# The float16 split of the early chunks is moved from layer 0 into layer 1 of a two-layer masked convolution

### Which function is being tuned?

```python
def conv(x, weight):                      # depthwise, 6 x 11 taps, per channel
    mask = tril(ones(H, W))               # H = W = 2048
    y = conv_general_dilated(where(mask, x, 0), weight, padding=((5, 0), (5, 5)), feature_group_count=16)
    return where(mask, y, 0)

def _gn(v):                               # 8 groups of 2 channels, over channels, H and W
    return (v - mean) / sqrt(var + 1e-5)

x = x + conv(_gn(x), L0_conv_weight)      # x: (1, 16, 2048, 2048), float32
x = x + conv(_gn(x), L1_conv_weight)
```

### What does the change do?

- An early chunk is scaled, corrected and masked in place in `store`, and only then the shifted x is added to it there, by one VectorE instruction that also sums it; ScalarE squares it. Its high and low parts are made in layer 1 (two chunks after each of the first 11 steps), by ScalarE and VectorE. The high part for statistics is no longer needed: the sum comes from the addition.
- The room of a shifted x is free once it is added, not once it is split. Upper copies: four when the room is first reused, then one at every odd chunk up to 8.
- Layer 1 takes `q` 0 to 4 of both channels first, then the early chunks. The tiny matmul of layer 1 writes into a spare corner of the bank of the second step.
- While x is loaded, ScalarE sums four of the 16 upper pieces in place of VectorE, eight upper pieces are loaded after the lower ones, and two early convolutions, not three, come after the tiny matmul of layer 0.

```diff
...
 LATE = [(ch, q) for ch in range(CPG) for q in range(FE)]
 NP0 = len(LATE)
-STATS_BEFORE = 3
+STATS_BEFORE = 2
 
...
 NOUT = NBIG - CPG + 1
 UP_LAST = 2
+UPS_AFTER_LOWS = 8
+UPS_SUMMED = (7, 9, 11, 13)
 
...
     late, ups = list(LATE), list(range(NUP))
     rest = []
-    while late or ups:
-        if late:
-            rest.append((LOW, late.pop(0)))
-        for _ in range(2 if len(ups) > 2 * len(late) else 1):
-            if ups:
-                rest.append((UP, ups.pop(0)))
+    while late:
+        rest.append((LOW, late.pop(0)))
+        if len(ups) > UPS_AFTER_LOWS:
+            rest.append((UP, ups.pop(0)))
+    rest += [(UP, n) for n in ups]
     rest, last = [i for i in rest if i[0] == LOW or i[1] < NUP - UP_LAST], [(UP, n) for n in range(NUP - UP_LAST, NUP)]
...
 UNITS = ([("early", k) for k in range(6)] + [("masks",)] + [("early", k) for k in range(6, NE - STATS_BEFORE)] + [("stats0",)]
          + [("early", k) for k in range(NE - STATS_BEFORE, NE)] + [("step0", s) for s in range(NS0)]
-         + [("step1", s) for s in range(AHEAD)] + [("stats1",)] + [("step1", s) for s in range(AHEAD, NS1)])
+         + [("step1", s) for s in range(NS1)])
 
...
 
 PLAN0 = """
-    whxABlurshrlyzvhcdrolikhYZpflgphefpfplggefhoepfilpfpfhkglgoheepilfpfhkgoliepfphkglgoeiefppgkgoeioefp
-    ikgkfgeppgepeppofipppfgkgeofiegkoeifkgfoeifgkfogeiegkfefgege
+    whxABlruhsrlyzohvcdilkhYZpplfhpfppgoglifffpphkglggohffilppphkgoglifffhkglggohppilffgogkippokikffgpgp
+    pfpgpoifpppgkfgofifgkgfogifgkofigkoik
     """.replace(" ", "").replace("\n", "")
 
-UPPER_B = 8
+UPPER_FIRST, UPPER_B = 4, 8
 
...
         def hi_lo_at(ch, q):
 
-            if q >= FE:
-                return chunk(ch, q)
             words = TPC * (PAD + nc_of(q))
...
             def load_up(n):
                 if n >= NBIG:
-                    sp.wait_ge(s_bn, BN_UPTO[UP, n - NBIG])
+                    if n - NBIG in UPS_SUMMED:
+                        sp.wait_ge(s_up_sum, 2 * (UPS_SUMMED.index(n - NBIG) + 1))
+                    else:
+                        sp.wait_ge(s_bn, BN_UPTO[UP, n - NBIG])
                 ch, k = divmod(n, UP_PIECES)
...
                 ch, q = FORMS[k]
                 if XS_AFTER[k] >= 0:
-                    sp.wait_ge(s_flo, XS_AFTER[k] + 1)
-                    sp.wait_ge(s_fsq, XS_AFTER[k] + 1)
+                    sp.wait_ge(s_mixed, XS_AFTER[k] + 1)
                 else:
...
             n_upper = 0
             for k in range(NE):
+                if XS_AFTER[k] >= 0 and n_upper < UPPER_B:
+                    for _ in range(UPPER_FIRST if n_upper == 0 else k % 2):
+                        store_upper(n_upper)
+                        n_upper += 1
                 load_xs(k)
-                if k >= NE - UPPER_B:
-                    store_upper(n_upper)
-                    n_upper += 1
 
...
                         pool.wait_ge(s_lo, k)
                     G.memset(pads(ch, q), 0.0).then_inc(s_pad, 1)
-                elif letter == "f":
+                elif letter == "p":
                     ch, q = FORMS[k]
                     w = min(IPC + 1, nc_of(q))
                     pool.wait_ge(s_fix0, 1)
-                    pool.wait_ge(s_mixed, k + 1)
+                    pool.wait_ge(s_scaled, k + 1)
                     last = TPC if q < NQ - 1 else TPC - 1
-                    v = diagonal(big_all, form_at(k), q, 0, last)
+                    v = diagonal(store[ch], CHUNK_AT[q], q, 0, last)
                     link(G.tensor_tensor(v, v, fix0[:, ch].unsqueeze(1).broadcast_to([P, last, 4]), ALU.add))
                     if last < TPC:
-                        at = last * nc_of(q) + 2 * last
-                        v = form_of(k)[:, at:at + 2]
+                        v = raw_of(ch, q)[:, last, 2 * last:2 * last + 2]
                         link(G.tensor_tensor(v, v, fix0[:, ch, 0:2], ALU.add))
-                    G.memset(pads(ch, q), 0.0).then_inc(s_fpad, 1)
-                    strip = tiled(form_of(k))[:, :, 0:w]
+                    strip = raw_of(ch, q)[:, :, 0:w]
                     G.tensor_tensor(strip, strip, mask_x1[:, :, 0:w], ALU.mult).then_inc(s_formed, 1)
...
                 v = diagonal(*out_at(s), q, first, last)
                 G.tensor_tensor(v, v, fix1[:, ch, 0:4].unsqueeze(1).broadcast_to([P, last - first, 4]), ALU.add).then_inc(s_fixed, 1)
+                for k in splits_after(s):
+                    if k >= CPG:
+                        pool.wait_ge(s_flo, k - CPG + 1)
+                    G.memset(pads(*SPLITS[k]), 0.0).then_inc(s_fpad, 1)
 
...
                 A.activation(raw_of(ch, q), early_ps(k), ACT.Identity).then_inc(s_raw, 1)
 
+            def sum_up(n):
+                m = UPS_SUMMED.index(n)
+                act.wait_ge(s_up[n % NBIG], 16 * (n // NBIG + 1))
+                for k, func in enumerate((ACT.Identity, ACT.Square)):
+                    if k + m:
+                        act.wait_ge(s_up_sum, 2 * m + k)
+                    A.activation(junk[:, 0:UP_WORDS], big[n % NBIG][:, 0:UP_WORDS], func, bias=NEG_SHIFT,
+                                 accum_out=acc_up[:, k, m:m + 1]).then_inc(s_up_sum, 1)
+
+            act.wait_ge(s_ps_zero, 1)
             act.wait_ge(s_shift, 1)
             for what, which in ACT_FIRST:
                 if what == "out":
                     early_out(which)
+                elif what == UP:
+                    sum_up(which)
                 else:
...
                     A.activation(parts(ch, q)[0][:, :, PAD:], ps0(k), ACT.Identity, scale=scale,
                                  accum_out=slot(0)).then_inc(s_zhi, 1)
-                    squares(ps0(k), scale, slot, 1 if q < 0 else TPC).then_inc(s_zsq, 1)
-                    n_sq[0] += 1
+                    squares(ps0(k), scale, slot, 1 if q < 0 else TPC).then_inc(s_junk, 1)
+                    n_junk[0] += 1
                 elif letter == "g":
                     ch, q = FORMS[k]
                     act.wait_ge(s_kw1, 1)
-                    act.wait_ge(s_formed, k + 1)
-                    act.wait_ge(s_fpad, k + 1)
-                    f = tiled(form_of(k))
-                    slot = sums_slot(ch, NS0 // CPG + k // CPG)
-                    A.activation(parts(ch, q)[0][:, :, PAD:], f, ACT.Identity, scale=SZ,
-                                 accum_out=slot(0)).then_inc(s_fhi, 1)
-                    squares(f, SZ, slot, TPC).then_inc(s_fsq, 1)
-                    n_sq[1] += 1
+                    act.wait_ge(s_mixed, k + 1)
+                    squares(raw_of(ch, q), SZ, sums_slot(ch, NS0 // CPG + k // CPG), TPC).then_inc(s_junk, 1)
+                    n_junk[0] += 1
                 elif letter == "r":
...
                 n = out_split(s)
                 A.activation(tiled(out_stage(s))[:, 0:n], ps1(s)[:, 0:n], ACT.Identity, scale=KS1[ch], bias=OB[ch]).then_inc(s_out_a, 1)
+                for k in splits_after(s):
+                    if k >= CPG:
+                        act.wait_ge(s_flo, k - CPG + 1)
+                    A.activation(parts(*SPLITS[k])[0][:, :, PAD:], raw_of(*SPLITS[k]), ACT.Identity, scale=SZ).then_inc(s_fhi, 1)
 
...
                     if lows_seen == 10:
                         mask_convs()
+                elif which in UPS_SUMMED:
+                    continue
                 else:
...
                 else:
                     n_up = at - LOW_PIECES
-                if lows_seen == len(LOWS) and ups_seen == NUP - UP_LAST:
+                if lows_seen == len(LOWS) and ups_seen == NUP1:
                     lows_seen = -1
                     dve.wait_ge(s_bn, BN_UPTO[what, which])
                     V.bn_aggr(AG_LOW, bn[:, 0:6 * LOW_PIECES])
                     link(V.bn_aggr(AG_UP1, bn[:, 6 * LOW_PIECES:6 * (LOW_PIECES + UP1_PIECES)]))
-                    low_n, up1_n = LOW_COUNT / N_GROUP, (NUP - UP_LAST) * UP_WORDS / N_GROUP
+                    low_n, up1_n = LOW_COUNT / N_GROUP, NUP1 * UP_WORDS / N_GROUP
+                    dve.wait_ge(s_up_sum, 2 * len(UPS_SUMMED))
+                    V.tensor_reduce(SUM_UP, acc_up[:], AX.X, ALU.add)
                     V.tensor_tensor(DEV1, AG_UP1[:, 0:1], NEG_SHIFT, ALU.add)
...
                     ch, q = FORMS[k]
                     dve.wait_ge(s_xs[k], 16)
-                    dve.wait_ge(s_scaled, k + 1)
-                    f = tiled(form_of(k))
-                    V.tensor_tensor(f, raw_of(ch, q), f, ALU.add).then_inc(s_mixed, 1)
-                elif letter == "e":
-                    ch, q = FORMS[k]
-                    hi, lo = parts(ch, q)
-                    dve.wait_ge(s_fhi, k + 1)
-                    V.scalar_tensor_tensor(lo[:, :, PAD:], tiled(form_of(k)), SZ, hi[:, :, PAD:], ALU.mult, ALU.subtract).then_inc(s_flo, 1)
-
-            dve.wait_ge(s_zsq, NS0)
-            dve.wait_ge(s_fsq, NE)
+                    dve.wait_ge(s_formed, k + 1)
+                    at = k // CPG
```

(91 more changed lines are left out.)

### What did one profiled run look like?

One profiled execution on the slowest core, in us unless ns is written; L12 is line 12 of the kernel. 1 busy time (PEld: TensorE's weight loads), 2 busy tenths in 40 slices (PEclk: granted clock), 3 DMA queues, 4 the chain that ended last, 5 costly groups with the idle time before them and its releaser, 6 DMA issues.

```text
span 464.2 us, 6061 instructions; the slowest of 8 cores (452.9 to 464.2 us)
## 1 busy us (share of the span) xinstructions
PE 411.8 (89%) x2332; PEld 260.6 (56%) x2332; DVE 234.6 (51%) x449; ACT 181.7 (39%) x246; POOL 62.1 (13%) x178
## 2 busy tenths in 40 slices
PE   4999799999779979949998550899999999999997
PEld 2786458776546535624555220356677556675665
DVE  2187695869978889997784354411011112011110
ACT  2343735354235597993966343110011101011123
POOL 2120400101000432111122021010000100000001
PEclk9968899999979998988999585799999999999999
DMA  6999999999160001115969663067988951322222
GB/s 195 300 324 312 327 327 329 315 329 331 68 161 9 1 1 47 45 52 116 225 175 223 175 126 124 0 227 243 261 164 174 253 192 80 143 119 97 114 114 91
DMA packets 15804, 80.15 MB, mean 173 GB/s; under 512 B 1952, under 2 KB 4384, under 8 KB 15008
## 3 DMA queue, kind: packets, MB, share of 16 engines
q1 hardware_dynamic: 15776, 79.77, 59.2%
HBM read 61.94 MB, written 34.59 MB: 208 GB/s over the span
## 4 chain that ended last, share of the span: by engine, by line
PE 60%; DMA 20%; DVE 13%; issue 2%; POOL 2%; ACT 2%; SPq 1%; POOLq 0%; ACTq 0%; DVEq 0%
PE psum L977 56%; DMA big<-xs 7%; DMA store<-xl 7%; DMA big<-xu 5%; DVE bn L730 5%; PE psum L1105 2%; PE psum L1039 2%; DVE store L902 2%; DVE big L897 1%; POOL big L556 1%; ACT store L601 1%; DVE sc L739 1%; DVE big L886 1%; DVE big L866 1%; DVE store L891 0%
## 5 line engine op out<-in xcount | busy, mean ns | idle before, releaser
L977 PE MATMUL psum<-store,wparts 128*128 128x384 f16 (+36 forms) x1530 | 221.7, 304 | 3.1 <-DVE big L886 3.1
L977 PEld LDWEIGHTS psum<-store,wparts 128*128 128x128 f16 x1530 | 138.7, 97 | 82.4 <-issue 5.5
L977 PE MATMUL psum<-store,bands 128*128 128x384 f32 (+23 forms) x384 | 120.6, 463 | 8.3 <-DMA bands<-wb 4.7
L977 PEld LDWEIGHTS psum<-store,bands 128*128 128x128 f32 x384 | 72.8, 203 | 43.2 <-issue 21.1
L950 DVE TENSOR_SCALAR big<-psum,sc 128x512 f32<-128x512 f32 (+10 forms) x16 | 15.0, 940 | 82.6 <-PE psum L977 81.4
L683 ACT ACTIVATE big<-psum,sc 128x512 f32<-128x512 f32 (+12 forms) x21 | 17.1, 816 | 88.7 <-PE psum L977 87.5
L730 DVE BATCH_NORM_STATS2 bn<-big 128x6 f32<-128x512 f32 x64 | 39.3, 679 | 22.6 <-DMA big<-xu 22.4
L730 DVE BATCH_NORM_STATS2 bn<-store 128x6 f32<-128x512 f32 (+4 forms) x88 | 44.1, 565 | 11.8 <-POOL store L536 11.7
L592 ACT ACTIVATE store<-psum 128x128 f32<-128x128 f32 (+10 forms) x22 | 17.7, 807 | 64.0 <-PE psum L977 62.0
L601 ACT ACTIVATE store<-store,sc 128x128 f32<-128x128 f32 (+15 forms) x32 | 37.2, 1195 | 12.6 <-DMA store<-xl 8.9
L977 PE MATMUL psum<-big,wparts 128*128 128x504 f16 (+5 forms) x168 | 36.8, 364 | 6.0 <-DVE store L886 6.0
(11 more groups left out here) (181 smaller groups left out, 279.3 us busy)
## 6 DMA issues: line engine op xcount, KB each, us to landing
big<-xu SPq DMA_DIRECT2D x16, 1023.5 KB, 22.1
out_u<-xu SPq DMA_DIRECT2D x16, 1023.5 KB, 14.5
store<-xl SPq DMA_DIRECT2D x2, 1032.0 KB, 19.5
out_l<-edges SPq DMA_DIRECT2D x2, 1024.0 KB, 7.3
store<-xl SPq DMA_DIRECT2D x2, 968.0 KB, 19.7
out_l<-big SPq DMA_DIRECT2D x2, 960.0 KB, 4.7
store<-xl SPq DMA_DIRECT2D x2, 904.0 KB, 24.5
store<-xl SPq DMA_DIRECT2D x2, 840.0 KB, 24.3
```

Source lines behind the costliest of these rows:

```text
L977: ins = T.matmul(out[:, t:t + cnt, o:o + width], wt, src[:, :, p0:p0 + width], start=b not in seen, stop=last_of[b] == n)
```

### How fast was the old version?

| | before |
|---|---|
| time, median of 3 runs | 465.35 us (465.3 to 466.9) |
| the profiled execution: its time, its span on the slowest core | 465.94 us, 464.2 us |
| spans of the 8 cores | 452.9 to 464.2 us |
| busy share of the span | TensorE 89%, VectorE 51%, ScalarE 39%, GpSimd 13% |
| tiny matmul of the sums of layer 0 | at 130.61 us |
| first float16 matmul of layer 0 | at 149.84 us |
| tiny matmul of the sums of layer 1 | at 287.02 us |
| waits of VectorE for loads of shifted x, 130 to 290 us | 26.6 us |

### What happened to the run time?

Faster: a run takes 5.9% less time than it did.

| | before | after |
|---|---|---|
| time, median of 4 runs each | 465.33 us | 438.15 us (437.58 to 439.3) |
| ratio, 95% interval | | 0.9413 (0.9382 to 0.9443) |
| profiled execution: its time, its span | 465.94 us, 464.2 us | 437.61 us, 435.8 us |
| TensorE busy, and the rest of the span | 411.8 us, 52.4 us | 405.1 us, 30.7 us |
| tiny matmul of the sums of layer 0 | 130.61 us | 131.71 us |

Of the 28.4 us between the spans, 21.7 us are idle time of TensorE and 6.7 us are busy time for the same 2332 matmuls, which ran at a higher granted clock (0.961 in the mean of that core, 0.934 before). By shape and number the matmuls are the same in both kernels.

The account below looks back on a forecast made before the run. Between the normalisations VectorE, ScalarE and loads of shifted x were taken as the bound, not TensorE. Gaps 23, clock 3, larger second step 2 and earlier sums 3 make 31 us: 465.4 - 31 = 434 us, range 424 to 450.

Parts of the forecast that it names:

- 20.5 us of ScalarE and 22.2 us of VectorE moved out of layer 0: Split work leaves the waiting part for layer 1, where both engines have over 130 us free.
- buffers of shifted x freed sooner: Between the two normalisations: the round trip that frees a buffer of shifted x gets shorter; no separate size given.
- About 23 of 29.9 us of idle go: TensorE's five idle gaps between the two normalisations, 29.9 us together, each ended by VectorE: about 23 us go.
- 3 us left in the middle of layer 0 and 4 us at its end: TensorE idle expected to stay: some 3 us mid-layer 0, about 4 us where the last late chunk leaves PSUM and is squared.
- 3 us for the clock: Matmuls behind TensorE's gaps run at a lower clock; fewer gaps were to save 3 us more.
- The sums of layer 0 3 us earlier: Sums of layer 0, now shared by ScalarE, were to come 3 us earlier.
- 2 us by the larger second step: The second step run ahead is a larger chunk, moving about 2 us of layer 1's work before the wait.
- The way to a slower kernel: Layer 1: 22 splits each hold TensorE up 0.93 + 1.02 us, costing 43 us, ending at 477 us; slower: chance 0.06.

### Why was the prediction right, and where its reasons were not?

The forecast was 434 us, from 31 us of gain, with a range of 424 to 450 us; 438.15 us was measured, 27.2 us less than before.

**The cause was only half seen.** The prediction rested the gain on 20.5 us of ScalarE and 22.2 us of VectorE moved out of layer 0, and on buffers of shifted x freed sooner. It gave no term to the third part: eight copies of 1 MB of the upper triangle, from input to output, that no longer go out between the last loads of shifted x but mostly earlier, at a time when the DMA engines of the old kernel were idle. The runs show that moving the copies is the main cause: done alone in the old kernel it cut 463.13 to 447.26 us, 15.9 us; and everything else without it gave 461.88 against 463.13 us, which is 0.2%. In the old kernel three of the last four loads of shifted x went out behind a copy that was still under way and landed after 12.7 to 16.3 us, VectorE stood idle 18.4 us before its last four additions, and work for TensorE waited behind those additions. The row of 26.6 us of waits for these loads was there to be read, and so was the line of the diff that moves the copies.

**The engines' work was the second limit, not the first.** It counts only once the copies are away: with the copies moved alone the ratio to the kernel before was 0.9659, with the whole change 0.9413, some 11 us less. Adding about the same amount of work to layer 0 again in the changed kernel cost 13 us (448.65 us), so the work alone could cover this step. What the sooner freed rooms gave by themselves was not measured; with the copies in the way they and all the rest together, in the order made for the new kernel, gave the 0.2%.

**"About 23 of 29.9 us of idle go": 16.9 us by the plain count.** The prediction had 3 us left in the middle of layer 0 and 4 us at its end. The end kept 0.79 us, but the middle 12.2 us: 6.20 us at 149 us, where TensorE now arrives at 142 us and must wait for the chain of scales on VectorE and the low part behind it, and 2.58 + 2.72 + 0.72 us behind low parts later on. The end of the late chunks moved from 254 to 251 us only. The 6.20 us are the other side of a gap that is gone: one early convolution more now fills the 5.33 us in front of the tiny matmul of layer 0, and TensorE then waits for the scales. With this pair left out, 23.1 us of the 29.9 went. So the size was near, but not the places: 6.0 us stayed in the middle in place of 3, and 0.8 us at the end in place of 4.

**"3 us for the clock": too little.** The same 2332 matmuls were busy for 6.7 us less. The mechanism holds: 20 matmuls of the same shapes behind a gap of 6.02 us had taken 6.46 us; behind the gaps of 6.20 and 2.72 us that remain they took 6.45 and 6.92 us, while the same 20 without a gap in front took 4.21 us. In the kernel before the granted clock was 0.76 from 200 to 214 us, with the gap, and 1.00 from 214 to 230 us, without one (1.00 is 2.4 GHz; a value between is a mean over a stretch at 1.2 and at 2.4 GHz):

```profile
200.00:214.00 14.00, 7.98 (x34) 3.56 (x32) 13.78 (x18) 11.49 (x22) 3.38 (x6) 0.76 0.15 44
214.00:230.00 16.00, 16.00 (x91) 8.61 (x90) 11.72 (x15) 9.51 (x13) 2.08 (x6) 1.00 0.98 211
```

The clock is the last figure but two of a row. The Trainium skill, page "TensorE: Matmul & The Clock Gate", section "What's actually happening", states that the array's clock is 1.2 GHz after idling and 2.4 GHz while it is busy; by that rule, the trace agrees (0.76 with the gap, 1.00 without). Fewer and shorter gaps thus pay twice, and here the second payment was 0.31 of the first (6.7 to 21.7 us).

**"The sums of layer 0 3 us earlier": this step failed.** The forecast gave 3 us to ScalarE's share in summing x while it is loaded. The sums were ready on VectorE 2 us earlier (128.3 against 130.5 us), but the tiny matmul ran at 131.71 us, 1.1 us later, since TensorE works in order too and one more early convolution stood in front. With the shared summing and the order of loading undone in the changed kernel the ratio to the kernel before was 0.9445 (437.82 us), against 0.9413 with them; the intervals overlap.

**"2 us by the larger second step": right in kind.** From the second halves to the last matmul TensorE took 10.04 + 158.78 = 168.8 us before and 11.44 + 154.33 = 165.8 us after, by the chain of waits of each; 3.0 us. At least 0.8 us of it is the clock: the first 12 matmuls took 4.96 us before and 4.15 us after, behind the same gap of 4.55 us.

**The way to a slower kernel did not come true.** Splits between two evacuations of PSUM were to cost up to 43 us. TensorE was busy for 154.00 of 154.00 us in layer 1 with 22 splits on each of the two engines.

**The sum.** Between the two profiled spans lie 28.4 us: 16.9 us of gaps between the two tiny matmuls, 4.8 us of other gaps (the 5.33 us before the tiny matmul of layer 0 are gone, and were not in the forecast), and 6.7 us of clock. The 2 us of the larger second step are no item beside these, as work done ahead of the sums shows as a smaller gap before them. Against the 31 us of the forecast, a gap term 6 us too large, one of 3 us that gave nothing and those 2 us were offset by 4.8 us of other gaps and by 3.7 us more of clock. That the sum came out near is in part luck: most of the gain hung on the copies, which had no term.

### What carries over to other kernels?

When a diff moves transfers as well as arithmetic, price each by itself. Keep a load that an in-order engine waits for from being issued behind a bulk copy: 384 KB landed here in 12.7 us or more behind one under way, in 3.4 us without. Put the copy where the queue is empty and nobody waits, here behind the sums of layer 0 (the DMA engines were idle from 150 to 170 us in the kernel before). Moving it out of the phase altogether can overfill the next one: with no copy at all in layer 0 the old kernel took 453.05 us, with them moved within it 447.26 us (ratios 0.9771 and 0.9659). And where two limits lie over each other, removing the lower one alone shows next to nothing (0.2% here), so test the parts of such a change both alone and left out.

### What was not expected of the hardware?

The time to landing of a load of the same size depends on the copies around it by a factor of two to seven. The DMA issues by size, from issue to landing (median us), first of the kernel before from 205 to 285 us:

```profile
out_u<-xu SPq DMA_DIRECT2D x8, 1023.5 KB, 14.5
...
big<-xs SPq DMA_DIRECT2D x2, 448.0 KB, 14.7
big<-xs SPq DMA_DIRECT2D x2, 384.0 KB, 9.8
```

then of the kernel with the copies moved alone, and of the changed kernel with the copies put back:

```profile
big<-xs SPq DMA_DIRECT2D x2, 448.0 KB, 5.7
big<-xs SPq DMA_DIRECT2D x2, 384.0 KB, 3.4
```

```profile
out_u<-xu SPq DMA_DIRECT2D x8, 1023.5 KB, 23.0
...
big<-xs SPq DMA_DIRECT2D x2, 448.0 KB, 22.8
big<-xs SPq DMA_DIRECT2D x2, 384.0 KB, 22.7
```

384 KB landed in 3.4 us without copies ahead. The 9.8 us are the median of two unlike loads: 6.9 us with the copy ahead just landed and the next one issued 0.4 us behind, and 12.7 us behind a copy under way. Where the copies follow each other closely it took 22.7 us, as long as the copy itself (23.0 us). In these two kernels seven loads of 384 and 448 KB were issued while the copy ahead was under way, and each landed 0.9 to 3.4 us after that copy: a small load in the queue takes the time of what was issued before it. The Trainium skill, page "DMA: Bandwidth & Descriptors", section "Two DMAs through the same engine are not ordered", says that within one queue of one DMA engine descriptors start in order. The trace agrees with that rule: all loads and copies here go out from one issuing engine, and the profile has them on one queue. That the copies issued just behind a load slow it too, as the 6.9 us against 3.4 us suggest, is not shown apart.
